# Moving a pipeline's side units to other slots, and writing its engine loop out as straight code

## The chip, the cores and the metric

The kernel runs on one core of one Trainium2 chip. The metric is the device time of one execution in microseconds (us). A core has five engines with instruction queues of their own, each executed in order: TensorE (PE, matmul; its weight loads are shown as PEld), VectorE (DVE), ScalarE (ACT), GpSimd (POOL) and SyncE (SP, here only a queue that issues DMAs). They meet through semaphores alone.

## The reference

One transformer layer on 8 batches of 512 tokens with 128 channels. What is computed, cut to what matters:

```python
mod = (silu(c) @ wmod).reshape(8, 6, 1, -1)          # shifts, scales and gates of each batch
h = layernorm(x) * (1 + ca) + sa
# attention: 16 heads, q, k and v of 16 channels each (real and imaginary half), causal, fp32
scores = (q_r @ k_r.T + q_i @ k_i.T) / sqrt(8)
probs = softmax(where(causal, scores, -inf))
x = x + ga * (concat(probs @ v_r, probs @ v_i) @ Wo)
h = layernorm(x) * (1 + cb) + sb
h_prev = h shifted by one token
r = sigmoid((mu_r*h + (1-mu_r)*h_prev) @ W_r.T)
k = (mu_k*h + (1-mu_k)*h_prev) @ W_k.T
x = x + gb * (r * (relu(k)**2 @ W_v.T))
```

## The kernel before

**The pipeline.** Every engine runs the same skeleton, an iteration over t from FIRST = -1 to LAST = 9 (`iterations`). One iteration has four groups g (STEPS), one for each four heads, and a group has twelve slots (SLOTS); three slots make a head. In each slot TensorE does two main pieces for two different groups. `p1_unit` multiplies queries by keys (tile `sq`, three PSUM banks), and DVE takes the row maxima from it (`max_unit`). `p2_unit`, two groups later (`group_at(g, 2)`), multiplies keys by queries with the maxima subtracted (tile `st`, two banks), and ACT takes the exponential into `probs` (`exp_unit`). Three groups later, POOL masks the diagonal blocks (`mask_probs`) and TensorE multiplies by the values (`pv_block`, four blocks, in the slots of PV_AT), into the bank `po`. So the `sq` matmul of a slot waits for the maxima of three slots before, and the `st` matmul for the exponential of two slots before.

**The maxima's way.** After slot 2 of the next group (MAXES_SLOT) POOL splits the 16 maxima in three bf16 parts (`shift_rows`), TensorE transposes them (units MT0 to MT3, slot 4), ACT copies them, and SP loads them by DMA into rows 96 to 98 of `q_stack` (`load_shifts`); slot 0 of the following group's `p2_unit` waits for that.

**The side units.** All else that TensorE does for a batch is cut in 22 units. The table SPARE gives each one a group, a slot, and the batch as a distance from t. OT0 to OT3 (TURNS) transpose the attention output of a group out of `out_t`, which ACT copied from `po` (`copy_out`); DVE reads them in the two slots that follow (`denom_inv`, `o_tok`). V0 and V1 make the values, HT and H2T transpose the normalised input and the second normalised input (read by ACT), Q0, K0, Q1, K1 project queries and keys, OB0 and OB1 transpose the attention output again, WO is the output projection in two halves, R, KT and KV are the feed-forward products. Units other than OT share two PSUM banks by turns, in the order of the table; a unit waits until the one two places ahead has been read (`user_before`). A unit is read one slot later, or READ_LAG slots later where DVE reads it.

**Side work on DVE.** `rest` (the remainder after the first bf16 part of Q and K, after ACT's cast), two `mixed` tiles in group 1 (slots MIX_END), which R and KT wait for, the statistics of both layer norms, `x1` from WO, and `rkv` from KV. In the kernel before, `x1`, four statistics and their aggregation stand one behind the other behind the last slot of group 3. POOL does the second and third bf16 part of Q and K (`low_parts`), the two normalisations, and some products, always behind the group's four masks.

**Stacks by DMA.** The bf16 parts of Q and K go to DRAM (`save_half`, six DMAs for a half, groups 2 and 3) and come back stacked in `q_stack` and `k_stack` (`stack_group`, two DMAs for a group). SP issues all of them in one order, and waits in it.

**The loop.** In `iterations` t = -1 to 2 and t = 6 to 9 are straight code, and t = 3, 4, 5 are one body run three times with a register. Semaphores waited on by count are lowered by 48 (UNITS) at the end of each turn (`left`, `taken`).

Of the kernel before, what the change touches and what calls it, by code (L numbers as in the profile page):

```python
# [79 lines left out]
LOOP_FIRST, LAG = 3, 2  # L80


def build(nc, x, cond_mod, qk_weights, weights, out):
# [1001 lines left out]
```

## Time and profile before

| | us |
|---|---|
| median of 3 runs | 443.91 |
| lowest and highest run | 441.65, 446.90 |
| time of the profiled execution | 447.15 |
| span of the profiled execution | 445.4 |
| busy: PE, DVE, ACT, POOL | 383.1, 328.8, 263.0, 234.9 |

The span is counted from the first to the last instruction; 1.75 us of the profiled execution's time lie around it. Busy time of PE is a union of overlapping matmuls, whose ends are modelled, so it says little of waits under a few tenths of a microsecond; the distance between the starts of two instructions says more. "Idle before" names the engine and the instruction that came last among what was waited for.

### The profile page before, as it was taken

How to read it: one execution, taken by the hardware profiler on the slowest of the kernel's cores; microseconds unless marked ns; L12 is line 12 of the kernel's file. 1: busy time of each engine (PE TensorE's matmuls, PEld its weight loads, DVE VectorE, ACT ScalarE, POOL GpSimd, SP SyncE). 2: the span in 40 equal slices, each digit the busy share in tenths (PEclk: the TensorE clock that was granted, in tenths of full speed). 3: DMA queues.
4: the chain of work that ended last, by engine and by line, in shares of the span. 5: the costliest groups of instructions: out<-in, count | busy, mean ns of one | idle time of the engine just before them, and what ended most of it. 6: DMA issues, size and time to landing. Idle time of an engine off the chain costs nothing. (4 is left out here: it accounts for less than half of the span.)

```text
span 445.4 us, 9379 instructions
## 1 busy us (share of the span) xinstructions
PE 383.1 (86%) x2844; PEld 207.1 (46%) x2844; DVE 328.8 (74%) x1304; ACT 263.0 (59%) x554; POOL 234.9 (53%) x413
## 2 busy tenths in 40 slices
PE   3867969999989998998899989998899989998725
PEld 3532426445545555455555544554455445542423
DVE  4468866888888887987798788888888878742132
ACT  2422655776676757775676667666767666666311
POOL 6431462466566674667466755676575543354410
PEclk9967798999999999999999999999999999996975
DMA  4294463355334652257225722554235622000000
GB/s 146 86 199 133 156 205 129 97 203 200 122 97 151 205 194 77 88 193 242 81 92 185 238 92 93 204 200 143 72 121 199 218 86 74 27 25 1 24 0 25
DMA packets 47293, 57.02 MB, mean 128 GB/s; under 512 B 4248, under 2 KB 41112, under 8 KB 47256
## 3 DMA queue, kind: packets, MB, share of 16 engines
q1 hardware_dynamic: 46776, 56.18, 38.0%
q10 hardware_dynamic: 480, 0.39, 0.6%
q8 instruction: 18, 0.29, 0.3%
q14 instruction: 19, 0.16, 0.1%
HBM read 28.91 MB, written 25.69 MB: 123 GB/s over the span
## 5 line engine op out<-in xcount | busy, mean ns | idle before, releaser
L771 DVE CUSTOM_DVE_ANT_0 sq<-sq,causal 128x512 f32<-128x512 f32 (+3 forms) x512 | 239.7, 512 | 62.4 <-PE sq L446 58.0
L588 ACT ACTIVATE probs<-st 128x384 f32<-128x384 f32 (+1 forms) x384 | 194.0, 530 | 123.5 <-PE st L423 121.3
L423 PE MATMUL st<-q_stack,k_stack 99*128 99x512 bf16 (+3 forms) x512 | 136.0, 308 | 22.1 <-ACT probs L588 16.3
L446 PE MATMUL sq<-k_stack,q_stack 96*128 96x512 bf16 (+3 forms) x512 | 135.9, 309 | 16.1 <-DVE shift L771 8.4
L935 POOL TENSOR_SCALAR_AFFINE_SELECT probs<-probs 128x512 f32<-128x512 f32 x128 | 78.2, 636 | 95.9 <-PEq L552 95.9
L461 PE MATMUL po<-probs,v_ones 128*32 128x512 f32 (+3 forms) x1024 | 83.3, 443 | 1.0 <-POOL probs L935 0.9
L423 PEld LDWEIGHTS st<-q_stack,k_stack 99*128 99x128 bf16 x512 | 44.3, 98 | 82.8 <-ACT probs L588 45.3
L446 PEld LDWEIGHTS sq<-k_stack,q_stack 96*128 96x128 bf16 x512 | 44.9, 100 | 58.9 <-DVE shift L771 38.8
L771 DVE DVE_READ_ACCUMULATOR2_ANT shift<- 128x1 f32 x512 | 71.5, 140 | 0.0
L461 PEld LDWEIGHTS po<-probs,v_ones 128*32 128x32 f32 x1024 | 26.9, 110 | 56.1 <-issue 53.8
L979 POOL TENSOR_TENSOR parts<-rest,parts 128x512 bf16<-128x512 f32 x32 | 37.1, 1160 | 7.3 <-ACT parts L605 5.0
L499 PE MATMUL spare<-hT,w_qk 128*128 128x512 f32 x60 | 34.0, 650 | 1.0 <-ACT hT L636 1.0
L977 POOL CAST parts<-rest 128x512 bf16<-128x512 f32 x28 | 17.1, 610 | 21.5 <-DVE rest L820 21.5
L820 DVE TENSOR_TENSOR rest<-spare,parts 128x512 f32<-128x512 f32 x30 | 20.6, 687 | 7.7 <-ACT parts L656 7.5
L922 POOL TENSOR_TENSOR shift<-shift 128x16 f32<-128x16 f32 x32 | 6.8, 214 | 35.1 <-PEq L558 35.1
L656 ACT CAST parts<-spare 128x512 bf16<-128x512 f32 x30 | 17.5, 583 | 8.8 <-PE spare L499 8.7
L620 ACT COPY out_t<-po 128x512 f32<-128x512 f32 x32 | 19.0, 593 | 5.2 <-PE po L461 5.2
L804 DVE RECIPROCAL denom_inv<-po 128x16 f32<-128x16 f32 x32 | 8.0, 249 | 17.7 <-PE po L478 17.7
L478 PE MATMUL po<-ident_f,out_t 128*128 128x128 f32 x128 | 19.6, 276 | 1.1 <-ACT out_t L620 1.1
L507 PE MATMUL spare<-w_rest,hT_v 128*128 128x128 f32 x128 | 18.7, 293 | 0.0
L507 PEld LDWEIGHTS spare<-w_rest,hT_v 128*128 128x128 f32 x128 | 17.7, 207 | 2.1 <-issue 1.3
L944 POOL TENSOR_TENSOR rstd<-var_eps,minus_half 128x4 f32<-128x4 f32 x16 | 16.7, 1046 | 2.9 <-POOLq L895 2.9
(92 smaller groups left out, 383.7 us busy)
## 6 DMA issues: line engine op xcount, KB each, us to landing
stacks_dram<-parts SPq DMA_DIRECT2D x30, 384.0 KB, 3.2
q_stack<-stacks_dram SPq DMA_DIRECT2D x30, 384.0 KB
k_stack<-stacks_dram SPq DMA_DIRECT2D x30, 384.0 KB
stacks_dram<-parts SPq DMA_DIRECT2D x30, 256.0 KB, 3.8
stacks_dram<-parts SPq DMA_DIRECT2D x30, 128.0 KB, 4.1
x_in<-in_x_dram SPq DMA_DIRECT2D x8, 256.0 KB, 3.4
x_res<-in_x_dram SPq DMA_DIRECT2D x8, 256.0 KB, 3.1
out_dram<-y SPq DMA_DIRECT2D x8, 256.0 KB, 4.3
```

The lines of the kernel that those rows point to most:

```text
L423: last = nc.tensor.matmul(ps[:, at:at + N - kb * P], lhsT=k_stack[0:SHIFTED, pg, h, kb * P:(kb + 1) * P], rhs=q_stack[0:SHIFTED, pg, h, kb ...
L446: last = nc.tensor.matmul(ps[:, at:end], lhsT=q_stack[0:STACK, g, h, qb * P:(qb + 1) * P], rhs=k_stack[0:STACK, g, h, 0:(qb + 1) * P], sta ...
L461: last = nc.tensor.matmul(po_bank[h * VW:(h + 1) * VW, kb * P:N], lhsT=v_ones[:, kb, pg * GH + h, :], rhs=probs[:, pg % 2, h, KB[kb]:KB[kb ...
L478: last = nc.tensor.transpose(ps[:, i * P:(i + 1) * P], out_t[:, i * P:(i + 1) * P], ident_f[:, :])
L499: last = nc.tensor.matmul(ps[:, :], lhsT=w_qk[:, i, half * P:(half + 1) * P], rhs=hT[:, :], start=True, stop=True)
L507: last = nc.tensor.matmul(ps[:, i * P:(i + 1) * P], lhsT=hT_v[:, i * P:(i + 1) * P], rhs=wv[:, half * P:(half + 1) * P], start=True, stop= ...
L588: nc.scalar.activation(probs[:, pg % 2, h, lo:hi], st_bank[slot % ST][:, 0:hi - lo], ACT.Exp, scale=SCALE).then_inc(exp_done, 1)
L620: nc.scalar.copy(out_t[:, :], po_bank[:, :]).then_inc(out_t_ready, 1)
L771: last = nc.vector.tensor_tensor_reduce(out=row, in0=row, in1=causal[:, N - (qb + 1) * P:N], scale=1.0, scalar=LOWEST, op0=ALU.add, op1=AL ...
L820: nc.vector.tensor_tensor(rest[:, i, :], ps[:, :], parts[:, i, half, 0, :], ALU.subtract).then_inc(read[u], 1)
L935: nc.gpsimd.affine_select(out=d, in_=d, compare_op=ALU.is_ge, fill=0.0, base=0, pattern=[[0, GH], [1, P]], channel_multiplier=-1).then_inc ...
L979: nc.gpsimd.tensor_tensor(parts[:, i, half, 2, :], rest[:, i, :], parts[:, i, half, 1, :], ALU.subtract).then_inc(lo_done[u], 1)
```

## The change

The tables of slots are new: the units of each group are spread over slots 0 to 11. The copy of `po` to `out_t` on ACT stands before the exponential of slot 11, not behind it, and all OT units stand in slot 0. H2T moves from the last slot of group 0 to slot 3 of group 1, K0 from group 1 slot 11 to slot 7, K1 from group 2 slot 11 to group 3 slot 1, V0 to slot 11. The second layer norm's statistics move from behind group 3 to slots 3, 4 and 5 of group 0. WO's second half comes four slots behind the first. On SP, the DRAM writes of half 0 are issued ahead of the load of the maxima in group 2 (for t > -1). POOL's order within a group follows the new slots. The loop is gone: all iterations are straight code, and the counters are no longer lowered.

```diff
 SPARE = {
-    "V1": (0, 1, -1), "MT0": (0, 4, -1), "HT": (0, 8, 1), "V0": (0, 10, 0), "H2T": (0, 11, -2),
-    "MT1": (1, 4, 0), "Q0": (1, 5, 1), "KT": (1, 8, -2), "K0": (1, 11, 1),
-    "R": (2, 0, -2), "Q1": (2, 3, 1), "MT2": (2, 4, 0), "KV": (2, 8, -2), "K1": (2, 11, 1),
-    "OB0": (3, 2, -1), "MT3": (3, 4, 0), "OB1": (3, 6, -1), "WO": (3, 8, -1),
+    "V1": (0, 1, -1), "MT0": (0, 4, -1), "HT": (0, 7, 1), "V0": (0, 11, 0),
+    "Q0": (1, 1, 1), "H2T": (1, 3, -2), "MT1": (1, 4, 0), "K0": (1, 7, 1), "KT": (1, 11, -2),
+    "R": (2, 1, -2), "Q1": (2, 3, 1), "MT2": (2, 4, 0), "KV": (2, 7, -2), "OB0": (2, 11, -1),
+    "K1": (3, 1, 1), "OB1": (3, 3, -1), "MT3": (3, 4, 0), "WO": (3, 7, -1),
 }
-TURN_SLOTS = (2, 2, 1, 1)
+TURN_SLOTS = (0, 0, 0, 0)
-PV_AT = {7: (0, 3), 9: (1, 2)}
+PV_AT = {5: (0, 3), 9: (1, 2)}
-COPY_SLOT = 11
+COPY_SLOT = 10
-READ_LAG = {'Q0': 2, 'K0': 1, 'Q1': 2, 'K1': 1, 'KV': 1, 'WO': 3}
-WO_SECOND = 2
-NORM_X = (3, (2, 6, 7))
-NORM_1 = 12
-MIX_END = (6, 9)
+READ_LAG = {'Q0': 2, 'K0': 2, 'Q1': 2, 'K1': 2, 'KV': 1, 'WO': 5}
+WO_SECOND = 4
+NORM_X = (3, (5, 7, 8))
+NORM_1 = (0, (3, 4, 5))
+MIX_END = (8, 11)
...
         def left(t, db, n):
-            return UNITS * (t + db - taken(t)) + n
+            return UNITS * (t + db) + n
...
         def iterations(eng, body):
-            for t in range(FIRST, LOOP_FIRST):
-                body(t, t)
-            with eng.Fori(LOOP_FIRST, LOOP_END) as tv:
-                body(LOOP_FIRST, tv)
-            for t in range(LOOP_END, LAST + 1):
+            for t in range(FIRST, LAST + 1):
                 body(t, t)
...
# SP
+                    if g == 2 and FIRST < t and works(t + 1):
+                        save_half(t, tv, 0)
                     load_shifts(t, tv, g)
                     if g == 2 and t == FIRST:
                         first_stack(0, ("Q0", "K0"))
                         first_stack(1, ("Q0",))
-                    elif g in (2, 3) and works(t + 1):
-                        save_half(t, tv, g - 2)
+                    if g == 3 and works(t + 1):
+                        save_half(t, tv, 1)
...
# PE (the same on ACT and DVE, with their counters)
-                if t == LOOP_FIRST:
-                    pe.sem_inc(exp_done, -UNITS)
-                    pe.sem_inc(max_done, -UNITS)
...
# DVE, behind x1 = WO + x_res
-                    dve.wait_ge(read[u], b1)
-                    norm_stats(x1, 1, 0)
-                    norm_stats(x1, 1, 2)
...
+                        if g == NORM_1[0] and works(t - 2):
+                            if slot == NORM_1[1][0]:
+                                dve.wait_ge(read["WO"], tv - 1)
+                                apart(dve)
+                                norm_stats(x1, 1, 0)
+                            if slot == NORM_1[1][1]:
+                                norm_stats(x1, 1, 2)
+                            if slot == NORM_1[1][2]:
+                                if works(t - 3):
+                                    dve.wait_ge(x1_norm_done, tv - 2)
+                                norm_aggr(1)
...
# POOL, behind the masks of each group
+                    if g == 1:
+                        if works(t - 2) and t < LAST:
+                            mixture_step(t, tv)
+                        if works(t + 1):
+                            low_parts(t, tv, "Q0")
+                        gate_weights(t, tv)
+                        if works(t + 1):
+                            low_parts(t, tv, "K0")
+                    if g == 2:
+                        if works(t - 2) and t < LAST:
+                            square_keys(t, tv)
+                        if works(t + 1):
+                            low_parts(t, tv, "Q1")
+                        if works(t - 2) and t < LAST:
+                            add_output(t, tv)
+                    if g == 3:
+                        if works(t + 1):
+                            low_parts(t, tv, "K1")
+                        if works(t + 2):
+                            normalise_x(t, tv)
```

`gate_weights`, `square_keys` and `add_output` are the products that stood in POOL's body before (the gated weights, `k_act`, `y`), with the waits they had.

## Rows read from the trace of the kernel before

**Rows 1.** Windows, one iteration each: stretch, us, busy of PE, PEld, DVE, ACT, POOL, clock, DMA.
```profile
112.62:159.78 47.16, 44.09 (x352) 24.00 (x351) 39.86 (x162) 32.05 (x69) 29.66 (x52) 1.00 0.46 154
159.78:207.16 47.38, 44.26 (x353) 24.09 (x352) 40.02 (x162) 32.04 (x69) 29.65 (x53) 1.00 0.45 150
207.16:254.96 47.80, 44.25 (x353) 24.08 (x352) 40.02 (x162) 32.03 (x69) 29.65 (x53) 1.00 0.44 150
254.96:302.72 47.76, 44.26 (x353) 24.17 (x352) 40.00 (x162) 32.03 (x69) 29.63 (x53) 1.00 0.44 149
302.72:349.74 47.02, 43.76 (x352) 23.98 (x351) 39.10 (x154) 32.05 (x69) 26.36 (x45) 1.00 0.43 145
349.74:394.24 44.50, 40.59 (x339) 22.41 (x338) 36.10 (x150) 29.06 (x64) 19.48 (x37) 1.00 0.21 72
```

**Rows 2.** Windows, same columns: the four groups of the iteration with t = 4.
```profile
205.37:218.07 12.70, 11.32 (x95) 6.33 (x93) 10.16 (x46) 8.16 (x18) 6.78 (x15) 1.00 0.37 128
218.07:229.95 11.88, 10.46 (x77) 4.75 (x75) 10.71 (x38) 8.89 (x20) 6.71 (x11) 1.00 0.27 89
229.95:241.62 11.67, 11.38 (x90) 6.42 (x89) 10.05 (x40) 7.73 (x18) 7.27 (x12) 1.00 0.55 190
241.62:253.16 11.54, 11.08 (x94) 6.57 (x93) 9.10 (x41) 7.25 (x16) 8.88 (x16) 1.00 0.58 199
```

**Rows 3.** Timeline of PE around t = 4: start, us, engine, line, operation [idle before].
```profile
216.41 1.05 PE L507 MATMUL spare<-w_rest,hT_v 128*128 128x128 f32 x8
217.30 0.33 PE L423 MATMUL st<-q_stack,k_stack 99*128 99x256 bf16 x2
...
217.63 0.60 PE L484 MATMUL spare<-ident_f,x_norm 128*128 128x128 f32 x4
218.07 0.38 PE L423 MATMUL st<-q_stack,k_stack 99*128 99x512 bf16 x1
...
218.51 0.33 PE L423 MATMUL st<-q_stack,k_stack 99*128 99x384 bf16 x1
218.67 0.33 PE L446 MATMUL sq<-k_stack,q_stack 96*128 96x384 bf16 x1
220.34 0.34 PE L423 MATMUL st<-q_stack,k_stack 99*128 99x256 bf16 x2 [1.34 <-ACT probs L588]
...
222.53 1.02 PE L499 MATMUL spare<-hT,w_qk 128*128 128x512 f32 x2
223.39 0.38 PE L423 MATMUL st<-q_stack,k_stack 99*128 99x512 bf16 x1
...
224.25 1.28 PE L461 MATMUL po<-probs,v_ones 128*32 128x512 f32 x16
225.47 0.34 PE L423 MATMUL st<-q_stack,k_stack 99*128 99x256 bf16 x2
```

**Rows 4.** Timeline: DVE's maxima of slots 0 and 3, PE's sq of slot 3; group 0, t = 4.
```profile
208.74 0.70 DVE L771 CUSTOM_DVE_ANT_0 sq<-sq,causal 128x512 f32<-128x512 f32 x1 [0.47 <-issue]
...
209.55 0.39 PE L446 MATMUL sq<-k_stack,q_stack 96*128 96x512 bf16 x1 [1.14 <-DVE shift L771]
...
210.50 0.73 DVE L771 CUSTOM_DVE_ANT_0 sq<-sq,causal 128x512 f32<-128x512 f32 x1
```

**Rows 5.** Timeline, the ACT copies at the border of groups 0 and 1, t = 4.
```profile
218.51 0.60 ACT L620 COPY out_t<-po 128x512 f32<-128x512 f32 x1
...
218.99 0.81 ACT L636 ACTIVATE h2T<-spare,mod_T 128x512 f32<-128x512 f32 x1
```

**Rows 6.** Timeline, DVE and POOL in group 1, t = 4.
```profile
223.00 0.42 DVE L809 TENSOR_TENSOR o_tok<-po,denom_inv 128x256 f32<-128x256 f32 x1
...
226.00 0.68 DVE L820 TENSOR_TENSOR rest<-spare,parts 128x512 f32<-128x512 f32 x1
...
227.62 1.16 POOL L979 TENSOR_TENSOR parts<-rest,parts 128x512 bf16<-128x512 f32 x1
...
227.93 1.40 DVE L789 SCALAR_TENSOR_TENSOR mixed<-step,w_rest,h2T 128x512 f32<-128x512 f32 x1
```

**Rows 7.** Timeline of SP's DMA issues, groups 2 and 3 of t = 0.
```profile
50.87 3.84 SPq L348 DMA_DIRECT2D stacks_dram<-parts  x6
...
58.60 0.78 SPq L331 DMA_DIRECT2D q_stack<-shift_T  x1
```

**Rows 8.** Timeline of PE, slot 0 of group 0, t = 1.
```profile
65.92 0.39 PE L423 MATMUL st<-q_stack,k_stack 99*128 99x512 bf16 x1 [2.94 <-DMA q_stack<-shift_T]
```

More of the change, by code:

```diff
@@ L88, in build @@
     assert C == P and TT == 4 and qk_weights.shape[1] == 2 * HEADS * HD
-    LOOP_END = B - 2
     FIRST, LAST = -1, B + 1
@@ L233, in works @@
             return 0 <= b < B
-        def taken(t):
-            return min(max(t - LOOP_FIRST, 0), LOOP_END - LOOP_FIRST)
         def left(t, db, n):
-            return UNITS * (t + db - taken(t)) + n
+            return UNITS * (t + db) + n
         def group_at(g, lag):
@@ L856, in body @@
                                 norm_aggr(0)
-                        if t == LAST and (g, slot) == (0, 0):
-                            norm_apply(x1, x1_norm, 1, x1_norm_done, B)
+                        if g == NORM_1[0] and works(t - 2):
[9 more added lines that the diff above has]
+                                norm_aggr(1)
+                                if t == LAST:
+                                    norm_apply(x1, x1_norm, 1, x1_norm_done, B)
                         if t == LAST and (g, slot) == (1, 0):
@@ L868, in body @@
                                     spare_read(u, t, tv, part=1)
-                        if g == STEPS - 1 and slot == NORM_1 and works(t - 1):
-                            if works(t - 2):
-                                dve.wait_ge(x1_norm_done, tv - 1)
-                            norm_aggr(1)
                     if t == LAST and g == 1:
@@ L882, in body @@
                                                 ).then_inc(y_done, 1)
-                if t == LOOP_FIRST:
-                    dve.sem_inc(sq_ready, -UNITS)
             make_gates()
@@ L998, in mixture_step, with gate_weights, square_keys, add_output @@
                 nc.gpsimd.tensor_tensor(step[:, :], h2T[:, 1:1 + N], h2T[:, 0:N], ALU.subtract).then_inc(step_done, 1)
+            def gate_weights(t, tv):
+                if works(t - 1):
+                    if t == 1:
+                        pool.wait_ge(s_gates, len(gate_bank))
+                        pool.wait_ge(s_w, 16)
+                    if works(t - 2):
+                        pool.wait_ge(ready["WO"], tv - 1)
+                    nc.gpsimd.tensor_tensor(wo_gated[:, :, :], wo[:, :, :],
+                                            gates[:, bass.ds(tv - 1, 1), 0, :].to_broadcast([P, 2, C]),
+                                            ALU.mult).then_inc(wo_gated_done, 1)
+                if works(t - 2):
+                    if works(t - 3):
+                        pool.wait_ge(ready["KV"], tv - 2)
+                    nc.gpsimd.tensor_tensor(wvT_gated[:, :], w_rkvT[:, 2, :],
+                                            gates[:, bass.ds(tv - 2, 1), 1, :].squeeze(1),
+                                            ALU.mult).then_inc(wv_gated_done, 1)
+            def square_keys(t, tv):
+                pool.wait_ge(read["KT"], tv - 1)
+                if works(t - 3):
+                    pool.wait_ge(ready["KV"], tv - 2)
+                nc.gpsimd.tensor_tensor(k_act[:, :], k_relu[:, :], k_relu[:, :], ALU.mult).then_inc(k_act_done, 1)
+            def add_output(t, tv):
+                pool.wait_ge(read["KV"], tv - 1)
+                if works(t - 3):
+                    pool.wait_ge(stored, 16 * (tv - 2))
+                nc.gpsimd.tensor_tensor(y[:, :, :], rkv[:, :, :], x1[:, :, :], ALU.add).then_inc(y_done, 1)
             def body(t, tv):
@@ L1032, in body @@
-                    if g == NORM_X[0] and t == FIRST:
-                        normalise_x(t, tv)
-                    if g >= 2 and works(t + 1):
-                        low_parts(t, tv, f"K{g - 2}")
-                    if g in (1, 2) and works(t + 1):
-                        low_parts(t, tv, f"Q{g - 1}")
-                    if g == 3 and works(t - 2) and t < LAST:
-                        pool.wait_ge(read["KV"], tv - 1)
-                        if works(t - 3):
-                            pool.wait_ge(stored, 16 * (tv - 2))
-                        nc.gpsimd.tensor_tensor(y[:, :, :], rkv[:, :, :], x1[:, :, :], ALU.add
-                                                ).then_inc(y_done, 1)
@@ L1044, in body @@
-                    if g == NORM_X[0] and FIRST < t and works(t + 2):
-                        normalise_x(t, tv)
+                    if g == 0:
+                        if works(t):
+                            copy_hT(t, tv)
+                        if works(t - 2):
+                            normalise_1(t, tv)
+                    if g == 1:
[6 more added lines that the diff above has]
+                            low_parts(t, tv, "K0")
```

30 lines of the change are left out of this document (1 added, 29 removed).

## Prediction

> **What bounds the kernel now.** I first read the windows of whole iterations, from one POOL split of the maxima in group 0 to the next [rows 1]. A full iteration takes 47.02 to 47.80 us. PE is busy for about 44, DVE for 40, ACT for 32, POOL for 30. So PE comes nearest to a bound, and no engine is full. The same view by group, from slot 0 to slot 0, gives 12.70, 11.88, 11.67 and 11.54 us at t = 4 [rows 2].
>
> Then the timeline of PE, for the distance between starts where nothing waits [rows 3]. A slot's `st` and `sq` take 0.44 us with 512 columns (218.07 to 218.51) and 0.33 in the two other forms (217.30 to 217.63, and 0.16 for one matmul at 218.51), so 1.10 for a head and 4.4 for a group. A pair of value blocks takes 1.22 (224.25 to 225.47) and some 0.08 ahead of it: 2.6 for a group. A four-matmul transpose (OT, HT, H2T, OB) takes 0.44 (217.63 to 218.07). V, R, KV and each half of WO take 0.89 (216.41 to 217.30), Q, K and KT 0.86 (222.53 to 223.39). MT I put at 0.1. A bare group is then 4.4 + 2.6 + 0.44 + 0.1 = 7.55. With their units the groups have
>
> - before: 10.2 (V1, HT, V0, H2T), 10.1 (Q0, KT, K0), 11.05 (R, Q1, KV, K1), 10.2 (OB0, OB1, WO);
> - after: 9.8 (V1, HT, V0), 10.55 (Q0, H2T, K0, KT), 10.6 (R, Q1, KV, OB0), 10.6 (K1, OB1, WO).
>
> Both sum to 41.6. Of t = 4's 47.8 some 6.2 us are waits of PE, 2.5, 1.8, 0.6 and 1.3 by group. The change can only earn from those.
>
> Two waits are large. At the border of groups 3 and 0 DVE does `x1`, the statistics and the aggregation in one piece, so the maximum of slot 0 starts at 208.74 and the `sq` of slot 3 idles PE for 1.14 [rows 4]. At the border of groups 0 and 1 ACT copies `out_t` and then reads H2T, 0.60 and 0.81 [rows 5], between the exponentials of slots 11 and 0, and the `st` of slot 2 comes 1.5 us late (218.67 + 0.17 to 220.34) [rows 3].
>
> **The change, part by part.** *Clump of DVE.* Only `x1` stays behind slot 11; statistics and aggregation go to slots 3, 4, 5 of group 0, where DVE has three banks' lead to catch up with. I take the 1.14 as gone and some 0.8 of smaller waits behind it; group 0 keeps 0.3 of 2.5. Cover: a group's maxima cost DVE 1.76 for three slots (208.74 to 210.50) [rows 4], 7.0 in all, and group 0 adds some 2 us against PE's 9.8.
>
> *ACT's two copies.* `copy_out` now stands ahead of exponential 11. PE has `sq` 10, slot 11, a unit and slot 0 (at least 1.4 us) before it needs the copy for OT, against ACT's exponential and 0.60 for the copy. H2T's read is in slot 4 of group 1. The 1.5 us go.
>
> *A new wait on a bank.* Side units use two banks by turns. In the new order the unit two places ahead of MT1 (slot 4) is Q0, which DVE reads in slot 3; MT3 stands so to K1. PE runs up to three slots ahead of DVE, so PE waits in slot 4 for DVE's slot 3. By hand for group 1, 0 being slot 0's `st`: `sq` 0 starts at 0.22, OT1 ends at 0.88, slot 1 at 1.2, Q0 at 2.1, slot 2 at 2.4, slot 3 at 2.85, H2T at 3.3, slot 4 at 3.65. DVE: maximum 0 from 0.6 to 1.2, 1 from 1.4 to 2.0, reciprocal to 2.2, 2 from 2.6 to 3.2, `o_tok` (0.42) to 3.6, 3 to 4.2, `rest` (0.68) to 4.9 [rows 6]. PE waits 4.9 - 3.65 = 1.2 us, in group 1 and again in group 3. Before, no side unit stood one slot behind such a read. Behind MT1 stand PE's slot 5 and the value blocks. Its bounds are 0.2 (DVE half a slot ahead) and 1.9 (two slots behind).
>
> *`mixed` and R.* Group 1 costs DVE 7.0 of maxima, 0.6 of OT, two `rest` (1.3) and two `mixed` (1.9 to 2.8): 10.8 to 11.7 against PE's 10.55 plus 1.2. The second `mixed` now stands behind slot 11, R in slot 1 of group 2, 1.3 us later. By the same counting DVE finishes maximum 11 at 12.5 and `mixed` at 13.6, PE is ready for R at 13.0 (11.8 for group 1, then slot 0, OT2 and slot 1): a wait of 0.6 to 0.9, taken as 0.8, between 0 and 1.6. POOL's work on K0 falls on it: `mixed` took 1.40 us beside a POOL subtraction of 1.16 [rows 6], and that pairing is in the 0.8.
>
> The Trainium skill (SBUF — State Buffer, "Who interferes with whom") says that a DVE instruction with two SBUF inputs and a GpSimd one that reads SBUF exclude each other, the later one waiting for all of the earlier. In the row `mixed` starts 0.31 after the subtraction and ends 0.55 after it, so the rule fits within some 0.2. If the subtraction began just ahead of the new `mixed`, the rule would make R's wait about 1.2 and the sum below 2 us worse.
>
> *The other side units.* V0, OB0, KT in slot 11 and K0, KV, HT in slot 7 have their bank's last reader three or more slots back; I cost them at nothing beyond PE's own time, and at 0.4 a batch (one exponential late) if that cover is gone; I put 0.3 in for the slots 3 to 5 of group 2, where ACT has R's and Q1's reads close together.
>
> *SP.* Group 2's writes (3.84 us of issue at t = 0 [rows 7]) come before the load of the maxima. K0 is ready some 1.4 us into group 2, so the load is issued near 6.5 us, and must land by 11.6. That is hidden unless the load takes 5 us; see the rivals. At t = 0 it helps: the writes waited for MT2 until 50.87, and traffic made `st` wait 2.94 us at 65.92 [rows 7, 8]. I take 2.0.
>
> *The loop.* Against the straight t = 2 (47.16) the turns t = 3, 4, 5 took 0.22, 0.64 and 0.60 more [rows 1], DVE idling 0.47 on issue alone [rows 4]. Straight code costs nothing new here: t = 2 and t = 6 are such. Gain 1.46.
>
> **Sum.** An iteration after is 41.6 + 0.3 + 1.2 + 0.8 + 0.3 + 1.2 = 45.4, and I add 0.6 for small waits that such counting misses (group 2 before lost 0.6 without any large one): 46.0. Against [rows 1], t = 2 to 6 save 1.16, 1.38, 1.80, 1.76 and 1.02, together 7.1 (the loop's 1.46 is in it). t = 7 takes 44.50 [rows 1] and has no Q, K, HT, so no wait of MT1 and MT3: I take 2.5, what group 0 lost. t = 1 has the DVE clump and no H2T: 2.0. t = 0: 2.0. t = 8: 1.0, since R no longer stands ahead of the exponentials' mark in group 2 and POOL masks a unit sooner. In all 7.1 + 2.5 + 2.0 + 2.0 + 1.0 = 14.6. The profiled execution took 447.15, 3.24 above the median of 443.91, so 432.55 by its own time and 429.3 by the median's.
>
> **Rivals.**
> *Banks never bind.* If DVE's slot 3 is done when PE gets to MT1 and MT3 (0.2 each), an iteration is 44.0; five save 10 more: 419. DVE's last read two slots behind PE in group 0 speaks against. Chance 0.10.
> *The waits only change place.* DVE, 40 of 47 us busy, sets the pace in groups 1 and 3, and PE waits as long at MT1, R and MT3 as it did at the borders. Then the iteration stays at 47.1, and what is left is the loop (1.5), t = 0 (2.0) and t = 8 (1.0): 439.4. For it: group 1's DVE sum of up to 11.7. Chance 0.20, of it 0.08 above 1% faster.
> *Slower: the load of the maxima gets stuck behind the writes.* Place: group 2, the load into `q_stack` behind six writes. At t = 0 such a load was issued at 58.60 and the matmul waited for it until 65.92, 7.3 us [rows 7, 8]. From 6.5 that is 13.8 against 11.8 needed: 2.0 a batch, and the stacks issued behind it some 0.9, seven batches (t = 0 to 6): 20 us, so 449.5. It costs something from a landing over 5.3 us, and gives over 1% slower from 7.1. Against it: in the full iterations the load of group 3 has writes behind it and never makes `st` wait. Chance 0.12, of it 0.03 within 1%.
>
> **Chances.** The forecast has 0.58, with a range of its own of 425 to 436. About 1% (4.4 us) is what a measurement of this kernel can tell from no change. Faster by more: 0.58 + 0.10 + 0.08 = 0.76; within: 0.12 + 0.03 = 0.15; slower: 0.09. The range is 421 to 443: it leaves out half of the first rival and most of the third.
>
> **What would show it.** PE's wait for DVE at slot 3 of group 0 and for ACT at slot 2 of group 1 gone; group 0 near 10.3 us, groups 1 and 3 near 12; a PE wait of about 1.2 us just ahead of MT1 and MT3, released by `rest`, and one of 0.8 ahead of R, released by `mixed`; no `st` wait on a DMA after t = 0; all full iterations alike. It is wrong if a full iteration stays above 47, if ACT becomes the releaser in slots 3 to 6, or if slot 0 of group 3 waits for `shift_T`'s load.

## The result, and the profile after

| | before | after |
|---|---|---|
| median, us (20 executions each) | 444.90 | 441.37 |
| lowest and highest, us | 441.40, 449.22 | 436.17, 445.22 |
| span of the profiled execution | 445.4 | 441.7 |
| busy: PE, DVE, ACT, POOL | 383.1, 328.8, 263.0, 234.9 | 372.4, 327.5, 260.9, 237.6 |

The ratio is 0.989, with a 95% interval of 0.986 to 0.992. The kernel became 1.1% faster, where 3.3% had been forecast. The time itself lies in the range, at its upper end. The profiled executions, 447.15 before and 443.45 after, are each some 2 us longer than their kernel's median, and the one of after is among the longer of its 20 (436.17 to 445.22); c below, whose profile is of an ordinary run, shows the two stalls of the next part in the same places (2.80 and 3.26 us).

The windows of whole iterations, cut at the same mark as [rows 1]; t = 1 to t = 7:

```profile
69.09:118.40 49.31, 42.49 (x326) 23.05 (x326) 35.47 (x145) 29.13 (x64) 22.72 (x42) 0.93 0.42 139
118.40:165.53 47.13, 42.80 (x353) 24.95 (x351) 39.79 (x160) 31.69 (x69) 30.14 (x54) 1.00 0.46 152
165.53:212.06 46.53, 42.79 (x353) 24.95 (x351) 39.79 (x160) 31.59 (x69) 30.10 (x53) 1.00 0.47 155
212.06:258.86 46.80, 42.79 (x353) 24.95 (x351) 39.79 (x160) 31.69 (x69) 30.12 (x53) 1.00 0.47 154
...
305.68:351.20 45.52, 41.67 (x342) 23.87 (x340) 38.12 (x148) 31.22 (x68) 26.91 (x46) 1.00 0.45 149
351.20:392.74 41.54, 39.57 (x342) 22.79 (x341) 35.33 (x150) 29.28 (x64) 19.78 (x38) 1.00 0.24 75
```

Beside [rows 1], and with t = 1 (45.25 before), this is what each stretch saved, in us; a minus is a loss. A stretch ends at the next mark; t = 0 is what lies ahead of the mark of t = 1 (67.37 before, 69.09 after), and t = 8 what lies behind the last one (51.16 before, 48.96 after).

| t | 0 | 1 | 2 | 3 | 4 | 5 | 6 | 7 | 8 | sum |
|---|---|---|---|---|---|---|---|---|---|---|
| forecast | 2.0 | 2.0 | 1.16 | 1.38 | 1.80 | 1.76 | 1.02 | 2.5 | 1.0 | 14.6 |
| measured | -1.72 | -4.06 | 0.03 | 0.85 | 1.00 | 0.94 | 1.50 | 2.96 | 2.20 | 3.7 |

Of the 10.9 us that are missing, t = 0 and t = 1 hold 9.8. The steady iterations hold 2.8, and t = 7 and 8 gave 1.7 more than was forecast. So the start and the steady iterations are two questions.

**t = 0 and t = 1.** The timeline of PE at t = 1, in the last slots of group 2 and the first of group 3:

```profile
98.39 0.60 PE L506 MATMUL spare<-ident_f,o_tok 128*128 128x128 f32 x4
102.27 0.39 PE L416 MATMUL st<-q_stack,k_stack 99*128 99x512 bf16 x1 [3.27 <-DMA q_stack<-shift_T]
...
103.99 1.91 PE L492 MATMUL spare<-hT,w_qk 128*128 128x512 f32 x2
```

Slot 0 of group 3 stands still for 3.27 us, for `shift_T` on its way into `q_stack`. At t = 0 the same matmul waits 3.36 us (53.30). SP's issues in group 2, at t = 1 and at t = 4:

```profile
90.77 5.00 SPq L339 DMA_DIRECT2D stacks_dram<-parts  x6
95.82 0.81 SPq L322 DMA_DIRECT2D q_stack<-shift_T  x1
```
```profile
232.89 4.60 SPq L339 DMA_DIRECT2D stacks_dram<-parts  x6
238.70 0.79 SPq L322 DMA_DIRECT2D q_stack<-shift_T  x1
```

Group 2 of t = 1 begins at 89.38 and its load is issued 6.44 us later; at t = 4 it begins at 232.01, and the load comes 6.69 us later. That is the 6.5 of the prediction, but only at t = 1 is it the writes that set it: there ACT had the maxima copied by 94.32, and SP was busy with the writes until 95.8. At t = 4 the writes were issued by 237.49, and the load went out as soon as ACT had copied `shift_T`:

```profile
238.42 0.25 ACT L634 COPY shift_T<-spare 48x128 bf16<-48x128 bf16 x1
```

In b below, with the writes behind it, the load comes just as late at t = 4 (6.69 us, 227.89 to 234.58), and PE does not wait for it. So in a full iteration the order costs only by a later landing; at t = 1 it costs by a later issue too. And without a feed-forward at t = 1 (no R, no KV) group 2 lasts only 9.6 us, so 3.2 are left for the load, where t = 4 leaves 5.0. And the load was seen to take 6.45 us at t = 1 (95.82 to 102.27) and 5.70 at t = 4 (238.70 to 244.40).

The clock makes it dearer. Windows at t = 1, and below them the start of t = 1 in the kernel before (of the last three columns the first is the granted clock):

```profile
82.00:83.00 1.00, 1.00 (x12) 0.21 (x8) 0.66 (x4) 0.38 (x2) 0.92 (x1) 0.73 0.42 160
83.00:84.00 1.00, 1.00 (x14) 0.34 (x7) 0.00 (x0) 0.00 (x0) 0.91 (x2) 0.50 0.13 46
84.00:85.00 1.00, 1.00 (x5) 0.56 (x4) 0.40 (x1) 0.68 (x2) 0.00 (x0) 0.50 0.47 139
85.00:86.00 1.00, 1.00 (x3) 0.45 (x3) 0.87 (x4) 0.41 (x1) 0.00 (x0) 0.57 0.43 127
...
94.00:99.00 5.00, 4.85 (x48) 2.13 (x40) 4.09 (x18) 3.24 (x9) 1.77 (x2) 1.00 0.64 225
99.00:102.30 3.30, 0.03 (x1) 0.04 (x1) 0.51 (x4) 0.93 (x3) 0.00 (x0) 1.00 0.31 108
102.30:106.00 3.70, 3.70 (x12) 2.02 (x13) 1.50 (x5) 1.09 (x2) 2.81 (x6) 0.59 0.23 69
```
```profile
67.37:71.00 3.63, 3.63 (x21) 3.19 (x21) 1.63 (x8) 1.59 (x4) 2.74 (x7) 0.62 0.43 156
```

Before 99 PE ran at 1.00, which is 2.4 GHz. It did nothing for 3.3 us, and then the granted clock was 0.59 on average over 3.7 us: for most of them the lower level, 1.2 GHz, a loss of 0.41 x 3.7 = 1.5 us. Q1's two matmuls show it, 1.91 us where [rows 3] have 1.02. The same happened from 82.5 to 85.9, behind PE's wait of 1.50 for MT1 (81.33): 1.7 us were lost there (0.27, 0.50, 0.50 and 0.43 of the four windows). But t = 1 of the kernel before, from which the forecast 43.25 was taken, had lost 1.4 in the same way (0.38 x 3.63). So t = 1 is 43.25, and 3.27 for the load, and 1.8 more for the clock than before: 48.3, against 49.31. The 1.0 that stays open is not settled. At t = 1 PE also waits for `rest` at MT1 (1.50) and MT3 (0.25) and for `o_tok` at OB1 (0.77, at 107.71), waits for which the prediction charged the full iterations, and not t = 1.

**A full iteration.** Windows by group, from slot 0 to slot 0, t = 4; it answers to [rows 2]:

```profile
209.59:220.09 10.50, 10.08 (x91) 6.24 (x89) 9.41 (x44) 7.56 (x17) 8.09 (x18) 1.00 0.52 156
220.09:232.01 11.92, 10.71 (x81) 5.45 (x79) 9.56 (x36) 8.45 (x19) 7.23 (x13) 1.00 0.27 89
232.01:244.40 12.39, 11.02 (x93) 6.63 (x91) 11.26 (x42) 8.07 (x19) 8.69 (x12) 1.00 0.57 193
244.40:256.38 11.98, 10.97 (x91) 6.62 (x92) 9.55 (x42) 7.60 (x17) 6.11 (x11) 1.00 0.51 175
```

Forecast were 10.1, 11.75, 11.7 and 11.8. The waits of PE in them, from its timeline:

```profile
225.07 0.22 PE L484 MATMUL spare<-ident_b,shift 128*128 128x128 bf16 x1 [1.21 <-DVE rest L808]
...
234.23 1.13 PE L524 MATMUL spare<-w_rest,mixed 128*128 128x128 f32 x8 [0.85 <-DVE mixed L777]
```

and of group 3, in the timeline of all engines (PEld is the weight load ahead of a matmul):

```profile
244.40 0.10 PEld L416 LDWEIGHTS st<-q_stack,k_stack 99*128 99x128 bf16 x1 [0.76 <-DMA q_stack<-shift_T]
...
248.17 0.63 PE L506 MATMUL spare<-ident_f,o_tok 128*128 128x128 f32 x4 [0.76 <-DVE o_tok L797]
...
249.38 0.22 PE L484 MATMUL spare<-ident_b,shift 128*128 128x128 bf16 x1 [0.25 <-DVE rest L808]
```

The two waits of the prediction stand where it put them: MT1 behind `rest` (1.21; 1.37 by the distance of starts) and R behind `mixed` (0.85; 1.0 by starts). MT3 waits only 0.25 for its `rest`, because OB1 ahead of it has waited 0.76 (0.97 by starts) for `o_tok`. And slot 0 of group 3 waits 0.76 in its weight load, for `shift_T`, and 0.69 by starts. The row of the matmul itself puts 0.52 of it on DVE's maxima; b shows that it is the load, since there the wait is gone. It is not alike in all iterations: by the rows of the matmul it is 0.86 at t = 2, 0.26 at t = 3 and 0.36 at t = 6. No wait for `x1` at slot 3 of group 0 and none for ACT at slot 2 of group 1 is left: those of [rows 4] and [rows 3] are gone. In slot 5 of group 0 one of 0.42 for ACT is left (213.58).

### The profile page after: what moved, and what is told of

It reads as the page before. It is cut to its first block and busy times, and to the rows that moved or that the text cites. A ratio compares the mean times of both kernels' runs of the same rounds, so it can differ in the third digit from the quotient of the medians.

```text
span 441.7 us, 9141 instructions
## 1 busy us (share of the span) xinstructions
PE 372.4 (84%) x2844; PEld 212.0 (48%) x2844; DVE 327.5 (74%) x1304; ACT 260.9 (59%) x554; POOL 237.6 (54%) x413
## 5 line engine op out<-in xcount | busy, mean ns | idle before, releaser
L925 POOL TENSOR_SCALAR_AFFINE_SELECT probs<-probs 128x512 f32<-128x512 f32 x128 | 80.7, 655 | 44.7 <-PEq L545 44.7
L416 PEld LDWEIGHTS st<-q_stack,k_stack 99*128 99x128 bf16 x512 | 47.3, 98 | 78.8 <-ACT probs L578 28.6
L933 POOL TENSOR_SCALAR var_eps<-mean_var 128x4 f32<-128x4 f32 x16 | 3.6, 226 | 36.3 <-DVE mean_var L705 35.9
L777 DVE SCALAR_TENSOR_TENSOR mixed<-step,w_rest,h2T 128x512 f32<-128x512 f32 x16 | 16.6, 1044 | 3.4 <-POOL step L988 3.4
L471 PEld LDWEIGHTS po<-ident_f,out_t 128*128 128x128 f32 x128 | 15.8, 142 | 6.8 <-ACT out_t L610 2.1
L514 PE MATMUL spare<-wo_gated,o_feat 128*128 128x128 f32 x128 | 17.7, 285 | 0.7 <-ACT o_feat L667 0.7
```

What stands on the lines that cost most here:

```text
L416: last = nc.tensor.matmul(ps[:, at:at + N - kb * P], lhsT=k_stack[0:SHIFTED, pg, h, kb * P:(kb + 1) * P], rhs=q_stack[0:SHIFTED, pg, h, kb ...
L471: last = nc.tensor.transpose(ps[:, i * P:(i + 1) * P], out_t[:, i * P:(i + 1) * P], ident_f[:, :])
L514: last = nc.tensor.matmul(ps[:, i * P:(i + 1) * P], lhsT=o_feat[:, a, i * P:(i + 1) * P], rhs=wo_gated[:, a, :], start=a == 0, stop=a == 1)
L925: nc.gpsimd.affine_select(out=d, in_=d, compare_op=ALU.is_ge, fill=0.0, base=0, pattern=[[0, GH], [1, P]], channel_multiplier=-1).then_inc ...
```

## The experiments

Ratios are to the kernel before, with 95% intervals. "Load" is the load of the maxima in group 2.

**a: the loop alone.** The old table, with the loop written out.

```diff
-            with eng.Fori(LOOP_FIRST, LOOP_END) as tv:
-                body(LOOP_FIRST, tv)
+            # all t as straight code, counters not lowered
```

> The kernel before with the loop alone written out. By the trace of before, the three loop turns took 0.22, 0.64 and 0.60 us more than the straight iteration t = 2. If that is the loop's cost: 1.5 us faster (ratio 0.9967), the iterations t = 3, 4, 5 at 47.2 each, and no 0.47 us of issue idle on DVE at the border. If the later turns were longer for another reason, they stay at 47.4 to 47.8 and the ratio is 1.000.

Windows of iterations, t = 2 and t = 5 (t = 3 and 4 took 47.14 and 47.16):

```profile
110.07:157.24 47.17, 44.10 (x352) 24.09 (x351) 39.89 (x162) 32.07 (x69) 29.66 (x53) 1.00 0.47 156
...
251.54:298.70 47.16, 44.10 (x352) 24.11 (x351) 39.88 (x162) 32.06 (x69) 29.65 (x53) 1.00 0.47 155
```

Measured 442.95, ratio 0.9955 (0.9918 to 0.9992). All are 47.16 where [rows 1] had 47.38, 47.80 and 47.76 for t = 3 to 5: the turns cost 0.22, 0.64 and 0.60, and straight code for them costs nothing that shows.

**b: the load ahead of the writes again.** After, with the writes of half 0 behind the load.

```diff
-                    if g == 2 and FIRST < t and works(t + 1):
-                        save_half(t, tv, 0)
                     load_shifts(t, tv, g)
...
-                    if g == 3 and works(t + 1):
-                        save_half(t, tv, 1)
+                    elif g in (2, 3) and works(t + 1):
+                        save_half(t, tv, g - 2)
```

> The changed kernel with one thing undone: on SP the writes of half 0 stand behind the load of the maxima in group 2 again. Theory 1 (the load of the maxima lands late because the writes are ahead of it): slot 0 of group 3 no longer waits, which gives back 3.3 us and some 1.7 us of half clock at t = 1, and 0.5 to 0.9 in each of t = 2 to 6, less up to 3 us at t = 0, where the writes come late as before: 7 us faster than the changed kernel, ratio to before 0.973. Rival (the load is late because MT2 and the stacks' loads are, whatever stands between): the wait stays, ratio 0.989.

Measured 435.02, ratio 0.9777 (0.9725 to 0.983), span 434.8. This one edit of SP's order gives back 6.9 us of span: 2.1 ahead of the mark of t = 1, 3.0 in t = 1 (46.34), 1.0 in t = 2 to 6 together, and the rest at the end. By the medians it is 6.4, by the two ratios 5.0 (0.9889 and 0.9777, each taken beside the kernel before). At t = 4 group 2 falls from 12.39 to 11.70 and the 0.7 at its end is gone. But the iteration is as long as it was (46.86, where after has 46.80), for group 0 takes 11.25 instead of 10.50: slot 0 of group 1 now waits for the load issued in group 0.

```profile
215.96 0.39 PE L414 MATMUL st<-q_stack,k_stack 99*128 99x512 bf16 x1 [0.58 <-DMA q_stack<-shift_T]
```

Such waits come and go (t = 3 and 5 take 46.10, t = 2 takes 47.75), so one iteration alone does not give the price. The order has another price at the start. PE's timeline at the start of t = 1, and what SP had issued:

```profile
65.41 0.61 PE L414 MATMUL st<-q_stack,k_stack 99*128 99x512 bf16 x1 [3.47 <-DMA q_stack<-shift_T]
```
```profile
49.81 3.99 SPq L339 DMA_DIRECT2D stacks_dram<-parts  x6
...
57.75 0.78 SPq L322 DMA_DIRECT2D q_stack<-shift_T  x1
58.64 4.56 SPq L339 DMA_DIRECT2D stacks_dram<-parts  x6
```

The load of group 3 now lies between the writes of both halves, and takes 7.7 us (57.75 to 65.41). That is [rows 8] again.

**h: between the two.** After, with Q0's three writes ahead of the load and K0's behind it.

```diff
                     if g == 2 and FIRST < t and works(t + 1):
-                        save_half(t, tv, 0)
+                        save_half(t, tv, 0, (0,))     # Q0 alone
                     load_shifts(t, tv, g)
+                    # then the three writes of K0
```

> The changed kernel with half 0's three writes of Q ahead of the load of the maxima in group 2 and its three writes of K behind it. Theory 1 (the load is late by the K writes: SP waits for K0's low part, then issues them for some 2 us, and their data go first): the wait of slot 0 of group 3 goes in t = 1 to 6 as in b_after_save_behind, and at t = 0 the Q half is out of the way of the group 3 loads, so st's 3.5 us wait at the start of t = 1 shrinks to 1 to 2: 2 us faster than b_after_save_behind, ratio 0.973. Rival (any writes ahead make the load late): a wait of 0.3 to 0.5 us per iteration remains, ratio 0.982.

Measured 434.45, ratio 0.9742 (0.9695 to 0.9789); t = 2 begins at 112.67, against 113.34 in b and 118.40 in after. The wait at slot 0 of group 3 is 1.15 at t = 0 and 1.74 at t = 1 (3.36 and 3.27 before the split), so at t = 1 it is halved and not gone, as it is in b. In time h and b cannot be told apart.

**l: the new order of SP on the old table.** a, with the writes of half 0 ahead of the load.

```diff
+                    if g == 2 and FIRST < t and works(t + 1):
+                        save_half(t, tv, 0)
                     load_shifts(t, tv, g)
```

> The kernel before, loop written out, with the writes of half 0 ahead of the load of the maxima in group 2 and nothing else: the SP edit of the change on the old table, where K0 is ready later. Theory 1 (a late load at slot 0 of group 3 is a matter of that order): st waits 1 to 4 us on the load at group 3 of t = 0 to 6, and the kernel is 7 to 20 us slower than a_before_straight, ratio 1.01 to 1.04. Rival (the new slots make the load late, the order alone does not): ratio 0.996, no wait on the load after t = 0.

Measured 441.81, ratio 0.9924 (0.9883 to 0.9965), so not slower, against what was expected. Windows of l: group 3 of t = 0, then groups 0 and 2 of t = 1, each from POOL's split of the maxima in it to the split in the next; and below the same of a:

```profile
53.53:63.26 9.73, 9.20 (x80) 4.67 (x78) 8.93 (x45) 6.58 (x16) 7.73 (x15) 1.00 0.68 235
63.26:73.48 10.22, 9.12 (x80) 4.67 (x79) 8.15 (x34) 7.60 (x17) 3.38 (x9) 1.00 0.36 119
...
83.57:95.64 12.07, 9.93 (x75) 4.47 (x73) 9.73 (x39) 7.28 (x17) 6.31 (x11) 1.00 0.56 194
```
```profile
52.23:65.27 13.04, 8.66 (x66) 3.64 (x64) 8.69 (x41) 6.46 (x15) 7.81 (x16) 0.94 0.61 204
65.27:77.85 12.58, 11.48 (x94) 6.90 (x92) 8.99 (x38) 8.14 (x18) 3.37 (x7) 0.92 0.31 109
...
87.94:98.31 10.37, 9.96 (x76) 4.49 (x74) 9.07 (x37) 7.18 (x17) 6.30 (x10) 1.00 0.63 220
```

Both effects are there. Group 2 of t = 1 loses 1.7 us (10.37 to 12.07), with `st` waiting 1.74 for the load (94.26), and the same wait is 1.05, 0.72 and 0.35 in the iterations that follow. But the start gains: 5.7 us in the two windows shown (13.04 to 9.73 and 12.58 to 10.22), as the stall of [rows 8] is all but gone (0.24), and the half clock behind it. 1.3 of that is lost ahead of them (l comes to 53.53 where a is at 52.23), with `st` waiting 0.89 for the load of group 2 of t = 0. So at the mark of t = 1 l is 2.0 ahead (63.26 against 65.27), which is the gain that the prediction expected at t = 0, and 3.0 at that of t = 2. In the new table it doesn't show, as there the same order stalls group 3 of t = 0 for 3.36 us.

**c: the two banks.** After, with H2T and OB1 behind MT1 and MT3, so that these stand two places further from `rest`.

```diff
-    "Q0": (1, 1, 1), "H2T": (1, 3, -2), "MT1": (1, 4, 0), "K0": ...
+    "Q0": (1, 1, 1), "MT1": (1, 4, 0), "H2T": (1, 5, -2), "K0": ...
-    "K1": (3, 1, 1), "OB1": (3, 3, -1), "MT3": (3, 4, 0), "WO": ...
+    "K1": (3, 1, 1), "MT3": (3, 4, 0), "OB1": (3, 5, -1), "WO": ...
```

> The changed kernel with H2T and OB1 moved from slot 3 to slot 5, behind MT1 and MT3, so that MT1 and MT3 use the bank that DVE's rest of Q0 and K1 does not hold, and OB1 has two slots more for o_tok. Theory 1 (PE's waits of 1.2 to 1.4 us in slots 3 and 4 of groups 1 and 3 are the spare bank's and o_tok's, and PE's time is what counts): both go, an iteration is 2.5 us shorter, 44.3 us at t = 4, and the kernel 13 us faster than the changed one, ratio to before 0.960. Rival (DVE sets the pace in these groups, the waits change place): an iteration shrinks by less than 1 us and the waits ahead of R or of sq grow; ratio 0.980 to 0.989.

Measured 447.48, ratio 1.0064 (1.0029 to 1.0099): slower than after, and than before. The waits of PE in group 3 (t = 4):

```profile
247.12 0.34 PE L416 MATMUL st<-q_stack,k_stack 99*128 99x256 bf16 x2 [0.42 <-ACT probs L578]
...
248.04 0.66 PE L506 MATMUL spare<-ident_f,o_tok 128*128 128x128 f32 x4 [0.42 <-DVE rest L808]
...
251.44 1.13 PE L514 MATMUL spare<-wo_gated,o_feat 128*128 128x128 f32 x8 [0.66 <-issue]
```

The wait at MT3 is gone, and the theory that it costs as much as it lasts is gone too. OB1 in slot 5 still meets `rest` (0.42), the `st` of that slot meets the exponential (0.42), and WO, which needs ACT's copy of OB1, now stands still for 0.66 (`<-issue`; some 0.9 by starts): the copy ends at 251.34 and WO starts at 251.44. In group 1 ACT reads H2T later, so `step` and both `mixed` come later. The groups are 12.1 (11.92 in after) and 12.9 (11.98): all of the gain changed place, and more. What of group 1's 12.1 is due to which of its small waits I did not settle.

**d: b and c together.** Both diffs.

> Both edits together. If both causes are real and separate, 20 us faster than the changed kernel, ratio to before 0.944. If the iterations are bound by DVE, not above what the better of the two gives, 0.973.

Measured 442.04, ratio 0.9934 (0.9899 to 0.9969); groups 10.50, 12.10, 11.48 and 12.90. The load costs 5.4 us in this table too (447.48 to 442.04); the banks' edit loses again.

**e: `mixed` earlier.** b, with MIX_END as before.

```diff
-MIX_END = (8, 11)
+MIX_END = (6, 9)
```

> The kernel b_after_save_behind with the two mixed tiles in slots 6 and 9 of group 1, as before the change, and not 8 and 11. Theory 1 (R waits 0.9 to 1.0 us in slot 1 of group 2 because mixed ends late): that wait goes, group 2 shrinks from 11.70 to 10.8 us in t = 2 to 7, and the kernel is 5 to 6 us faster than b_after_save_behind, ratio to before 0.965. Rival (DVE is the pace of group 1, so the maxima of slots 6 to 11 come 0.9 us later instead and hold sq): group 1 grows by what group 2 loses, ratio 0.978.

Windows by group, groups 1 and 2, t = 4:

```profile
209.04:220.96 11.92, 10.71 (x80) 5.45 (x79) 10.03 (x33) 8.48 (x19) 7.13 (x11) 1.00 0.27 89
220.96:231.60 10.64, 10.64 (x93) 6.68 (x91) 9.88 (x41) 7.38 (x17) 8.54 (x12) 1.00 0.56 193
```

Measured 431.24, ratio 0.970 (0.9644 to 0.9757). R's wait is gone: group 2 falls from 11.70 to 10.64, and group 1, in which `mixed` now stands, stays at 11.92. An iteration takes 45.04 (t = 3 and 4; t = 5 takes 45.78, with 0.55 for a load in it). By the medians (of two separate sets of runs) e is 3.8 us faster than b, less than the 5 to 6 expected; the rival, that group 1 grows by what group 2 loses, is refuted.

**f: `rest` earlier.** b, with Q0 and K1 read one slot sooner, and OB1 behind MT3.

```diff
-READ_LAG = {'Q0': 2, 'K0': 2, 'Q1': 2, 'K1': 2, ...
+READ_LAG = {'Q0': 1, 'K0': 2, 'Q1': 2, 'K1': 1, ...
-    ... "OB1": (3, 3, -1), "MT3": (3, 4, 0), ...
+    ... "MT3": (3, 4, 0), "OB1": (3, 4, -1), ...
```

> The kernel b_after_save_behind with DVE reading Q0 and K1 (rest) one slot earlier, and OB1 one slot later, behind MT3. Theory 1 (PE waits in slots 3 and 4 of groups 1 and 3 for rest and o_tok, and its time is what counts): MT1's wait falls from 1.4 to 0.5 us, the two waits of group 3 from 1.4 to 0.8, groups 1 and 3 from 11.92 and 11.98 to 11.1 and 11.4: 8 to 10 us faster than b_after_save_behind, ratio 0.958. Rival (as c_after_bank suggests, the next wait, of st in slot 5 for the exponential, or WO's for OB1's copy, is right behind): less than 3 us, ratio 0.972 to 0.978.

Measured 431.31, ratio 0.970 (0.9652 to 0.975). PE's waits in groups 1 and 3, t = 4:

```profile
217.50 0.22 PE L482 MATMUL spare<-ident_b,shift 128*128 128x128 bf16 x1 [0.50 <-DVE rest L806]
...
240.90 0.63 PE L504 MATMUL spare<-ident_f,o_tok 128*128 128x128 f32 x4 [1.06 <-DVE o_tok L795]
```

MT1 waits 0.50 instead of 1.21, and group 1 falls by as much (11.92 to 11.22). Group 2 gives 0.16 of it back (11.70 to 11.86), as R now waits 1.01 for `mixed`. Group 3 does not move (12.02): OB1 waits 1.06 for `o_tok` from its new place. By the medians f is 3.7 us faster than b, between what the theory and the rival expected. So in group 3 it was not `rest` alone that bound, but also the data of OB1: `o_tok` of OT3 is finished in DVE's slot 2, and the new table asks for it in PE's slot 3.

**g: the clump alone.** a, with only the second layer norm's statistics moved to slots 3 to 5 of group 0.

```diff
-NORM_1 = 12
+NORM_1 = (0, (3, 4, 5))
```

> The kernel before, loop written out, with the second norm's statistics moved to slots 3, 4 and 5 of group 0 and nothing else. If the clump behind slot 11 cost what PE idled there (0.7 us at t = 3 plus smaller waits behind it): group 0 falls by 1.0 to 1.4 us in t = 1 to 7, 7 to 10 us in all, ratio to before 0.975. If it only moved a wait: within 2 us of a_before_straight, ratio 0.991 to 0.996.

Measured 438.85, ratio 0.9866 (0.982 to 0.9912). An iteration falls from 47.16 to 46.56, all of it in group 0 (12.77 to 12.17). PE's wait for DVE at slot 3 of group 0 is gone. In a it is 0.65 (206.20), and in before itself it is 0.66 at t = 2 (114.44), ahead of the loop; so of the 1.14 in [rows 4] some 0.5 belonged to the loop's turn, on which DVE idled 0.47, and 0.65 to the clump. A new one of 0.33 for `o_tok` stands at 210.85. PE's wait for ACT in slot 2 of group 1 is as it was (1.32, at 218.86).

**k: the copy ahead.** g, with `copy_out` before exponential 11.

```diff
-COPY_SLOT = 11
+COPY_SLOT = 10
```

> As g_before_stats, and ACT's copy of po ahead of the exponential of slot 11 (COPY_SLOT 10); H2T stays in slot 11. Theory (the other part of group 0's loss is ACT's copy and H2T read between the exponentials of slots 11 and 0, 0.60 and 0.81 us): the copy's 0.6 us goes in t = 2 to 7, group 0 from 12.17 to 11.6, 3 to 4 us faster than g_before_stats, ratio 0.978. Rival (the copy holds up exponential 11 instead): no difference, 0.987.

Measured 436.24, ratio 0.9795 (0.9745 to 0.9844); an iteration falls from 46.56 to 46.07. The sum came as expected, the place did not: group 3 gave 0.38 and group 0 only 0.11, and `st` at the border of groups 0 and 1 still waits 0.82 for ACT. H2T's read stands there too, and this table leaves it; H2T's move was not run by itself.

**i: the single gains together.** b, with e's `mixed`, Q0 and K1 read sooner, MT3 ahead of OB1, and OB1 and WO where their data is ready.

```diff
-READ_LAG = {'Q0': 2, 'K0': 2, 'Q1': 2, 'K1': 2, 'KV': 1, 'WO': 5}
-WO_SECOND = 4
-MIX_END = (8, 11)
+READ_LAG = {'Q0': 1, 'K0': 2, 'Q1': 2, 'K1': 1, 'KV': 1, 'WO': 4}
+WO_SECOND = 3
+MIX_END = (6, 9)
-    "K1": (3, 1, 1), "OB1": (3, 3, -1), "MT3": (3, 4, 0), "WO": (3, 7, -1),
+    "K1": (3, 1, 1), "MT3": (3, 4, 0), "OB1": (3, 6, -1), "WO": (3, 8, -1),
```

> All repairs on the changed kernel: writes of half 0 behind the load, mixed in slots 6 and 9, rest of Q0 and K1 one slot earlier, OB1 in slot 6 behind MT3 and WO in slots 8 and 11. Theory 1 (PE's time and four separate waits make the iteration): groups 10.5, 11.2, 10.65 and 11.2 us, an iteration 43.6, ratio to before 0.950. Rival (OB1's copy or the exponential of slot 5 takes over in group 3, as with OB1 in slot 5): group 3 stays at 12.0 to 12.9, an iteration at 44.4 to 45.3, ratio 0.963 to 0.972.

Measured 428.36, ratio 0.961 (0.9559 to 0.9655). Groups 1 and 2 add up (11.21 and 10.67); group 3 stays at 12.3, and the iteration at 44.7 to 45.1, as the rival had it and not the theory (43.6). In group 3 `st` waits 0.42 for the exponential and WO 0.60 on issue (236.71, 240.79), the two that c showed; how to be rid of them stays open.

**j: and the start.** i, with Q0's writes ahead of the load at t = 0 only.

> As i_all, and at t = 0 alone the three writes of Q go ahead of the load in group 2. Theory 1 (at t = 0 both halves' writes and two loads crowd, and st waits 3.5 us at the start of t = 1): 1 to 2 us faster than i_all. Rival (the total of bytes in that stretch decides): no difference.

```profile
197.17:207.67 10.50, 10.08 (x90) 6.25 (x89) 9.20 (x43) 7.79 (x17) 6.86 (x15) 1.00 0.40 134
207.67:218.88 11.21, 10.71 (x80) 5.45 (x79) 10.10 (x33) 8.34 (x19) 7.14 (x11) 1.00 0.29 95
218.88:229.55 10.67, 10.67 (x92) 6.68 (x91) 9.90 (x41) 7.38 (x17) 8.54 (x12) 1.00 0.57 193
229.55:241.87 12.32, 11.25 (x92) 6.57 (x91) 10.21 (x46) 7.95 (x18) 7.58 (x15) 1.00 0.62 211
```

Measured 425.96, ratio 0.956 (0.9519 to 0.9602), span 422.6. This is the fastest version: 4.4% under the kernel before, and 15 us under the change as it was made.

## Why the prediction was wrong in size

**The step on SP, at t = 1 to 6.** This is the step that failed. It puts the load of the maxima behind the writes at nothing, as "hidden unless the load takes 5 us", and the third rival names 5.3 as the point from which it costs. The load took 5.7 at t = 4 and 6.45 at t = 1, both within what the prediction had in a row (7.3, [rows 7, 8]). The prediction's own sign of being wrong, a wait of slot 0 of group 3 for the load of `shift_T`, came: 3.36 at t = 0, 3.27 at t = 1, 0.7 at t = 4. So the rival's mechanism held, at a third of its 2.0 us in a full iteration, and it was given a chance of 0.12. That the time still fell into the range, by 1.6 us, is luck. The reason given against it, that group 3's load has its writes behind it and never waits, is no evidence for a load that has its writes ahead of it. And the rival took all seven iterations alike. The deadline is the length of the group, and groups without a feed-forward are 2 us shorter: one number, 11.6, stood for t = 4's 11.7 and for t = 1's 9.6.

**t = 0.** "I take 2.0" was right about the stall it looked at: l shows it gone on the old table, and 2.0 won. It did not ask whether the same order makes a new stall in the group before, which it does (3.36 us at 53.30). Nor did it count at the start the waits for `rest` that it counts in the full iterations, and PE has two of them ahead of the mark of t = 1, 1.74 at 37.78 and 0.91 at 59.66. Measured were -1.7 instead of 2.0. b gives 2.1 of it back; how the rest divides was not tested.

**The clock.** The prediction counts a wait at its length. In the first iterations a wait of 3.27 cost 4.8, and one of 1.50 cost 3.2, since PE ran at the lower level behind both. The trace of before has such a place, behind the 2.94 of [rows 8] (granted clock 0.59 from 66 to 70), and it was not read for this. In the steady iterations waits of 1.2 us left the clock at 1.00. A wait of such a length does not always bring the lower level: b's PE waits the same 1.50 at MT1 of t = 1 (83.01), and its granted clock is 1.00 from 71 to 112; l's waits 1.74 at 94.26, with 1.00 behind it. What tells these from the others no run here settles, so the 4.8 and the 3.2 are what was seen at these two places, and no price of a wait.

**The full iteration, 46.0 forecast and 46.8 measured.** MT1 (1.2 forecast, 1.4 measured) and R (0.8, 1.0) hold, in place, releaser and size, so the hand run of slots is a way to find such waits ahead. For group 3 it was right in the sum alone: 1.2 at MT3 were 0.4 there and 1.0 at OB1. The step that failed asked of each unit who had read its bank, and not also whether its data was ready; OB1 had moved from slot 6 to slot 3, one slot behind the `o_tok` that it transposes. The load's 0.7 is the third piece. Together 1.4 + 1.0 + 0.7 + 1.0 + 0.4 = 4.5 of waits where 3.2 were in the sum, and 0.7 of smaller ones where 1.2 were: 41.6 + 5.2 = 46.8. The 0.7 is what is left over, and was not read one by one.

**The clump and the copy.** Group 0 came out at 10.50, 0.7 of waits where 0.3 were forecast (0.42 of them for ACT, 213.58), so their sum nearly held in the new table. The split did not. "The 1.14 as gone and some 0.8 of smaller waits behind it" read all of 1.14 as the clump's, though [rows 4] has the loop's 0.47 in front of it, which the prediction had named for the loop too. As the sum was made of what is left after, and not of what is removed, this went into no number twice; but the clump alone is 0.65 and brought 0.6 (g). The copy brought 0.5 (k) of the 1.5 that it was to share with H2T's move.

**What held, and what only seemed to.** The loop (1.46 forecast; a shows 47.16 throughout). The 1.14 for DVE and the 1.34 for ACT are gone. The time at t = 7, which has no MT1 or MT3 wait (2.96; 2.5 forecast). t = 8 gave 2.20 where 1.0 was forecast, and that is no proof of its two reasons: PE of the kernel before ran at a granted clock of 0.57 from 404 to 412 while busy for 7.5 of the 8 us, and after's at 1.00. The second rival, that the waits only change place, had 47.1 for an iteration, and the measured 46.5 to 46.8 (47.13 at t = 2) lies nearer to that than to the forecast 46.0. It is refuted only as a whole: group 0 fell by 2.2 of the 2.6 forecast, and e shows that with one wait taken away an iteration does shrink. c and group 3 of f and i show how near it was: an edit that takes away one wait there meets another of the same size.

**`mixed` beside POOL.** The timeline of DVE and POOL at the border of groups 1 and 2, t = 4:

```profile
229.53 0.75 DVE L777 SCALAR_TENSOR_TENSOR mixed<-step,w_rest,h2T 128x512 f32<-128x512 f32 x1
...
232.38 1.16 POOL L969 TENSOR_TENSOR parts<-rest,parts 128x512 bf16<-128x512 f32 x1
...
232.51 1.57 DVE L777 SCALAR_TENSOR_TENSOR mixed<-step,w_rest,h2T 128x512 f32<-128x512 f32 x1
...
233.49 1.08 POOL L925 TENSOR_SCALAR_AFFINE_SELECT probs<-probs 128x512 f32<-128x512 f32 x1
```

The second `mixed` fell on K0's subtraction, as foreseen, and took 1.57, where the first took 0.75 with nothing on POOL beside it. R starts 0.15 after it. By the rule cited in the prediction (the Trainium skill, SBUF — State Buffer, "Who interferes with whom") it would run only behind the subtraction and end at 232.38 + 1.16 + 0.75 = 234.29; it ended at 234.08, so the trace agrees within some 0.2, and R's wait of 1.0 lies between the 0.8 taken and the 1.2 of the rule. e moves it to where it costs nothing.

## What to carry to other kernels

Give each load its own deadline, in the shortest stretch in which it occurs, and count what its queue and the DMA engines have to do before it: the order of two issues on SP was worth 5 to 7 us here, a third to half of what the whole change was forecast to bring. For each unit that moves, ask two questions, who last read the buffer it writes and when its own inputs are ready, and ask again in the groups that start and end the pipeline. Then try the parts one by one: the loop, the statistics and the copy alone, on the old table (k), gave more than the whole change.
